# Skip projection moved to the message stage, first stage reordered, delta-rule inverse in place over four turns, mask and key scaling on GpSimd

## What was changed

- Node stage: the product with W_skip is taken out; the turned tile is stored to memory instead. TensorE turns tile t+1 before it projects tile t, and VectorE's order is moments, products, normalization, head sums.
- Message stage: loads the turned tiles, multiplies them by W_skip (the bias as a matmul of one row of ones), and stores the skip rows; 52 tiles before the exchange of the maxima across partitions, 28 after it. The blank fill of the aggregate table is issued by ScalarE.
- Route: four buffers of turned tile pairs instead of two.
- Delta rule: the matmul that adds a large negative number above the diagonal is dropped; instead GpSimd zeroes the masked half of the query product in each turn and of the inverse's block once in four turns. The inverse is made in place, in one array with the sign turned, in four turns instead of two. GpSimd scales the keys, behind both gathers. The running sums of the log decays are made once in four turns.

```diff
+            def normed(t, b, dve):
                 dve.wait_ge(*G.after(t, "rstd"))
-                dve.wait_ge(*T.after(t - 2, "xT"))
+                dve.wait_ge(*TT.after(t - 2, "xT"))
                 nc.vector.tensor_scalar(xn[:, b], x[:, b], mv[:, b, 0:1], rstd[:, b], ALU.subtract, ALU.mult).then_inc(*LN.done("xn"))
...
-            def scores(t, i, b, dve):
-                dve.wait_ge(*T.after(t, "skip"))
-                dve.wait_ge(*out.after(i, b, 1))
-                nc.vector.tensor_tensor(skip[:, b], p_s[b][0:TP, :], bskip[0:TP, :], ALU.add).then_inc(*V.done("skip"))
+            def products(t, b, dve):
                 dve.wait_ge(*S.after(t, "h"))
                 dve.wait_ge(*V.after(t - 1, "adst"))
                 nc.vector.tensor_tensor(prod[:, 0], row[:, b, ROW_H:ROW_W], att[0:TP, 0], ALU.mult).then_inc(*V.done("psrc"))
                 nc.vector.tensor_tensor(prod[:, 1], row[:, b, ROW_H:ROW_W], att[0:TP, 1], ALU.mult).then_inc(*V.done("pdst"))
+
+            def scores(t, i, b, dve):
                 dve.wait_ge(*V.after(t, "psrc"))
+                dve.wait_ge(*out.after(i, b, 1))
                 nc.vector.tensor_reduce(row[:, b, 0:H], heads(prod[:, 0]), AX.X, ALU.add).then_inc(*V.done("asrc"))
                 dve.wait_ge(*V.after(t, "pdst"))
...
-                norm(0, 0, 0, dve)
+                dve.wait_ge(weights, 48)
+                for b in range(2):
+                    moments(b, 0, b, dve)
+                    normed(b, b, dve)
                 for i in turns(dve, NT // 2 - 1):
-                    norm(i * 2 + 1, i, 1, dve)
-                    scores(i * 2, i, 0, dve)
-                    norm(i * 2 + 2, i + 1, 0, dve)
-                    scores(i * 2 + 1, i, 1, dve)
-                norm(NT - 1, NT // 2 - 1, 1, dve)
-                scores(NT - 2, NT // 2 - 1, 0, dve)
-                scores(NT - 1, NT // 2 - 1, 1, dve)
+                    for b in range(2):
+                        t = i * 2 + b
+                        moments(t + 2, i + 1, b, dve)
+                        products(t, b, dve)
+                        normed(t + 2, b, dve)
+                        scores(t, i, b, dve)
+                for b in range(2):
+                    products(NT - 2 + b, b, dve)
...
+                def transposes(t, b):
+                    pe.wait_ge(*LN.after(t, "xn"))
+                    pe.wait_ge(*ST.after(t - 2, "xT"))
+                    for c in range(KC):
+                        last = nc.tensor.transpose(p_t[b][:, c * TP:(c + 1) * TP], xn[:, b, c * P:(c + 1) * P], k["ident"][0:TP, 0:TP])
+                    last.then_inc(*TT.done("xT"))
+
+                def project(t, b):
+                    pe.wait_ge(*ST.after(t, "xT"))
+                    pe.wait_ge(*S.after(t - 2, "h"))
+                    for c in range(KC):
+                        last = nc.tensor.matmul(p_h[b][0:TP, :], xT[:, b, c], w[:, c], start=c == 0, stop=c == KC - 1)
+                    last.then_inc(*T.done("h"))
+
+                give_credit(pe, T, TT)
+                pe.wait_ge(weights, 48)
+                transposes(0, 0)
+                with pe.Fori(0, NT // 2 - 1) as i:
                     for b in range(2):
...
-                        for c in range(KC):
-                            last = nc.tensor.matmul(p_h[b][0:TP, :], xT[:, b, c], w[:, 0, c], start=c == 0, stop=c == KC - 1)
-                        last.then_inc(*T.done("h"))
-                        pe.wait_ge(*V.after(t - 2, "skip"))
-                        for c in range(KC):
-                            last = nc.tensor.matmul(p_s[b][0:TP, :], xT[:, b, c], w[:, 1, c], start=c == 0, stop=c == KC - 1)
-                        last.then_inc(*T.done("skip"))
+                        transposes(i * 2 + 1 + b, 1 - b)
+                        project(i * 2 + b, b)
+                transposes(NT - 1, 1)
+                for b in range(2):
...
+                sp.dma_start(w[:], a["L0_gnn_W_skip"].rearrange("(c p) n -> p c n", p=P)).then_inc(weights, 16)
...
+                def store(t):
+                    sp.wait_ge(*SK.after(t, "skip"))
+                    for part in PARTS:
+                        sp.dma_start(tile_rows(d["skip"], t, part), skip[part, t % 2]).then_inc(*skip_out.done(t % 2))
...
+                def skipped(t):
+                    act.wait_ge(*TK.after(t, "skip"))
+                    if t >= 2:
+                        act.wait_ge(*skip_out.after(t // 2 - 1, t % 2))
+                    nc.scalar.copy(skip[:, t % 2], p_k[t % 2][0:TP]).then_inc(*SK.done("skip"))
...
+                for t in range(FIRST):
+                    skipped(t)
+                act.wait_ge(*MV.after(0, "shifted"))
                 nc.scalar.activation(ex[:], e[:], ACT.Exp).then_inc(exps, 1)
                 nc.scalar.activation(loop[:], loop[:], ACT.Exp).then_inc(exps, 1)
+                for t in range(FIRST, NT):
+                    skipped(t)
 
             @block.tensor
...
+                def skip_rows(t):
+                    pe.wait_ge(*xT_in.after(t // NX, t % NX))
+                    pe.wait_ge(*SK.after(t - 2, "skip"))
+                    nc.tensor.matmul(p_k[t % 2][0:TP], k["ones"][0:1, 0:TP], bskip[:], start=True, stop=False)
+                    for c in range(KC):
+                        last = nc.tensor.matmul(p_k[t % 2][0:TP], xT[:, t % NX, c * TP:(c + 1) * TP], w[:, c], start=False, stop=c == KC - 1)
+                    last.then_inc(*TK.done("skip"))
...
+                nc.tensor.matmul(p_r[0:TP, 2 * TP:2 * TP + 1], k["ident"][0:TP, 1:TP + 1], dst1[:, 0:1], start=True, stop=True).then_inc(*MT.done("ids_across"))
+                pe.wait_ge(weights, 80)
+                for t in range(FIRST):
+                    skip_rows(t)
...
+                last.then_inc(*MT.done("maxima_across"))
+                for t in range(FIRST, NT):
+                    skip_rows(t)
...
         p_g = [m.ps(f"p_g{b}") for b in range(4)]
-        weights = m.sem("weights")
...
+                def shown(w):
+                    p, b = w.at(M), w.buf(M, 2)
+                    pool.wait_ge(*VL.after(p, "pm1"))
+                    held(pool, passed_pool)
+                    nc.gpsimd.affine_select(out=pm[:, b], in_=pm[:, b], pattern=[[0, H], [1, P]], compare_op=ALU.is_ge, fill=0.0, base=0, channel_multiplier=-1).then_inc(*GL.done("pm"))
+
+                def scaled_keys(w):
+                    p, b = w.at(M), w.buf(M, 2)
+                    pool.wait_ge(*VL.after(p, "exk"))
+                    pool.wait_ge(*xk_in.after(w.at(M, 2), b))
+                    pool.wait_ge(*TC.after(w.at(M - 2), "s"))
+                    held(pool, passed_pool)
+                    nc.gpsimd.tensor_tensor(heads(kd[:, b]), heads(xk[:, b, 0:DIM]), over_c(exk[:, b]), ALU.mult).then_inc(*GL.done("kd"))
+
+                def masked_lanes(w, ahead):
+                    g, odd = group(w, ahead), (w.t + ahead) // 4 % 2
+                    pool.wait_ge(lanes_in, g.of(16, 16))
+                    held(pool, passed_pool)
+                    nc.gpsimd.affine_select(out=lane[:, odd], in_=lane[:, odd], pattern=[[-1, TR], [1, TR]], compare_op=ALU.is_ge, fill=0.0, base=0, channel_multiplier=0).then_inc(*GX.done("masked"))
...
                     if w.begun(L):
                         gather_late(w)
-
+                    if w.begun(M):
+                        scaled_keys(w)
+                        shown(w)
+                    if w.t % 4 == 3 and w.begun(5):
+                        masked_lanes(w, 5)
...
-                def lanes(w, ahead, rows, first=False):
-                    g = group(w, ahead)
-                    if first:
-                        dve.wait_ge(*SX.after(g, "init"))
-                        diagonal = lane_x[:].rearrange("p i j -> p (i j)")[:, 0:TR * TR:TR + 1]
-                        nc.vector.memset(diagonal, 1.0).then_inc(*VX.done("diag"))
+                def lanes(w, ahead, rows):
+                    g, odd = group(w, ahead), (w.t + ahead) // 4 % 2
+                    y = lane[:, odd]
+                    if rows[0] == ROWS[0]:
+                        dve.wait_ge(*GX.after(g, "masked"))
+                        nc.vector.memset(y.rearrange("p j i -> p (j i)")[:, 0:TR * TR:TR + 1], -1.0).then_inc(*VX.done("diag"))
                     for j in rows:
                         n = TR - 1 - j
-                        part = lane_p[:, 0:n * j].rearrange("p (i c) -> p i c", c=j)
+                        part = lane_p[:, 0:n * j].rearrange("p (c i) -> p c i", i=n)
                         dve.wait_ge(*VX.after(g, "diag" if j == ROWS[0] else f"x{j - 1}"))
-                        nc.vector.tensor_tensor(part, lane_a[:, j, j + 1:TR].unsqueeze(2).to_broadcast([P, n, j]),
-                                                lane_x[:, j, 0:j].unsqueeze(1).to_broadcast([P, n, j]), ALU.mult).then_inc(*VX.done(f"p{j}"))
+                        nc.vector.tensor_tensor(part, y[:, j, j + 1:TR].unsqueeze(1).to_broadcast([P, j, n]),
```

(153 more changed lines are left out.)

322 lines of the change are left out of this document (158 added, 164 removed).

## The computation

```python
# graph layer (after a layer norm of x)
identity = x @ W_skip + b_skip                  # the skip path
h = (x @ W_gat).reshape(N, 8, 64)
a_src, a_dst = (h * att_src).sum(-1), (h * att_dst).sum(-1)
# softmax over each node's incoming edges (10000 edges and a loop for every node), weighted sum of h[src]
out = gelu(batch_norm(segment_sum(alpha * h[src], dst) + gat_bias)) + identity
# routed layer (after a layer norm): 2 of 4 experts for every token, 8 heads, one state S of 64 x 64 per expert and head
def step(S, x):
    S = S * exp(gt)
    delta = (vt - einsum('k,kv->v', kt, S)) * bt
    S = S + kt[:, None] * delta
    return S, einsum('k,kv->v', qt * scale, S)
# gated, normed, times Wo, plus the residual
```

## The kernel as it stood

| | |
|---|---|
| median of 3 runs | 6847.93 us (6827.55 to 6852.0) |
| profiled execution | 6824.76 us, span 6823.0 us |
| TensorE busy | 5367.3 us (79%) |
| VectorE busy | 3779.8 us (55%) |
| ScalarE busy | 2482.3 us (36%) |
| GpSimd busy | 2084.4 us (31%) |
| mean granted TensorE clock | 0.877 |

### Profiler output for the unedited kernel

How to read it: one execution, slowest core, us unless ns; L and a number is a source line. 1 busy time by engine, 2 the same in 40 slices (tenths; PEclk the granted TensorE clock), 3 DMA queues, 4 the chain that set the end, 5 groups by cost and what they waited for, 6 DMA issues and landing times. The chain is left out here.

```text
span 6823.0 us, 145400 instructions
## 1 busy us (share of the span) xinstructions
PE 5367.3 (79%) x46453; PEld 3557.9 (52%) x46453; DVE 3779.8 (55%) x8115; ACT 2482.3 (36%) x5794; POOL 2084.4 (31%) x1912
## 2 busy tenths in 40 slices
PE   6689910045799999468799999989998999999787
PEld 5344400011344444223577777777777777777433
DVE  5355511644566666400465656666666566656688
ACT  1111100011344444101554555555555555555322
POOL 4100055732466666353111111111111111111344
PEclk6899965589899999789888889899898999989899
DMA  1233353567555555586343434444444444444687
GB/s 31 85 93 93 94 150 89 141 184 207 158 159 165 161 164 158 78 79 112 99 111 106 116 105 114 109 111 123 112 115 111 120 111 111 121 109 114 184 237 221
DMA packets 971988, 863.53 MB, mean 127 GB/s; under 512 B 676270, under 2 KB 697523, under 8 KB 971266
## 3 DMA queue, kind: packets, MB, share of 16 engines
q1 hardware_dynamic: 826047, 573.73, 32.5%
q0 software_dynamic: 133024, 261.57, 14.3%
q10 hardware_dynamic: 12320, 20.49, 0.8%
HBM read 497.65 MB, written 357.01 MB: 125 GB/s over the span
## 5 line engine op out<-in xcount | busy, mean ns | idle before, releaser
L1269 PE MATMUL tokens_p_w<-tokens_w,tokens_xT 128*125 128x512 f32 x1920 | 859.3, 597 | 0.0
L1684 POOL DMA_INDIRECT delta_xv<-values,delta_idx_l x162 | 158.3, 977 | 2001.1 <-DVE delta_s L1731 2000.5
L1269 PEld LDWEIGHTS tokens_p_w<-tokens_w,tokens_xT 128*125 128x125 f32 x1920 | 348.9, 188 | 388.7 <-issue 388.5
L1761 DVE TENSOR_TENSOR delta_bm<-delta_e,delta_dec 128x512 f32<-128x512 f32 x338 | 216.0, 680 | 491.6 <-PE delta_e L1920 483.2
L1822 ACT ACTIVATE delta_dec<-delta_e,delta_xe 128x128 f32<-128x128 f32 x1352 | 385.7, 368 | 275.3 <-PE delta_e L1915 275.2
L1719 DVE TENSOR_TENSOR delta_lane_x<-delta_lane_x,delta_lane_p 128x30 f32<-128x30 f32 (+2 forms) x1230 | 409.0, 333 | 42.9
L1914 PE MATMUL delta_e<-delta_gb,all_before 128*128 128x512 f32 x676 | 426.7, 718 | 0.2 <-ACT delta_gb L1808 0.2
L1715 DVE TENSOR_TENSOR delta_lane_p<-delta_lane_a,delta_lane_x 128x30 f32<-128x30 f32 (+2 forms) x1230 | 405.0, 329 | 34.8
L1808 ACT ACTIVATE delta_gb<-all_at_or_after,delta_xe 128x128 f32<-128x128 f32 x1360 | 415.9, 392 | 13.0 <-DMA delta_xe<-keys,delta_idx_e 13.0
L1401 PE MATMUL route_p_g<-route_w,route_xT 128*125 128x512 f32 x640 | 318.0, 660 | 99.8 <-DMA route_xT<-xT 99.1
L1998 PE MATMUL delta_c<-delta_r,delta_U 128*128 128x64 f32 x2560 | 358.6, 299 | 33.4 <-DVE delta_r L1730 33.4
(11 more groups left out here) (357 smaller groups left out, 11639.5 us busy)
## 6 DMA issues: line engine op xcount, KB each, us to landing
o<-delta_o SPq DMA_DIRECT2D x160, 256.0 KB, 2.3
values<-tokens_row SPq DMA_DIRECT2D x80, 448.0 KB
within<-delta_bm SPq DMA_DIRECT2D x672, 32.0 KB, 1.7
delta_lane_a<-within SPq DMA_DIRECT2D x42, 512.0 KB
inv<-delta_lane_x SPq DMA_DIRECT2D x41, 512.0 KB, 2.7
invT<-delta_lane_t SPq DMA_DIRECT2D x41, 512.0 KB, 4.0
delta_U<-invT SPq DMA_DIRECT2D x648, 32.0 KB
xT<-tokens_xT SPq DMA_DIRECT2D x80, 250.0 KB, 2.7
```

The costliest lines, as they stand in the source:

```text
L1269: last = nc.tensor.matmul(p_w[j][b][0:TP, :], xT[:, b, c], w[:, j, c], start=c == 0, stop=c == KC - 1)
```

## On the chip

Change in run time: -5.8%.

The changed kernel takes 6449.43 us (median of 4 runs, 6410.13 to 6457.52), the kernel before 6837.74 us beside it: a ratio of 0.942, with a 95% interval of 0.938 to 0.946. The profiled execution's span is 6446.7 us at a mean granted clock of 0.907. The forecast was 6180 us with a range up to 6370, so the direction was right and the size was not: the two traces differ by 376 us, the forecast's sum was 665.

The account below looks back on a forecast made before the run. The prediction took TensorE to be near its limit in the node stage and delta rule: 6848 - 285 (node stage) + 20 (skip traffic) - 400 (delta rule), about 6180 us, range 6020 to 6370.

Parts of the forecast that it names:

- the forecast's sum: Whole kernel: 285 us saved in the node stage, 20 us added for skip traffic, 400 us saved in the delta rule.
- Node stage: 285 us forecast: Node stage: a tile falls from 8.4 us to about 4.8 us, saving about 285 us over 80 tiles.
- products in VectorE's wait for the root: Node stage: VectorE's 1.3 us wait for the root is filled by the products.
- Delta rule: 2.5 us a turn forecast: Delta rule: each turn of 18.7 us gets 2.5 us shorter, 400 us over 160 turns.
- the mask matmuls and the small sums: Delta rule, TensorE: mask matmuls and three quarters of three small sums go, about 1.4 us a turn overlapped.
- 0.4 us a turn at the inverse's end: Delta rule: 0.4 us taken off the gain, as the inverse finishes one turn later, close to its first use.
- The lift of the clock: Delta rule: fewer TensorE gaps raise the granted clock from 0.90, worth about 0.5 us a turn.
- The rival of the forecast: Delta rule: GpSimd's in-order queue delays gathers and update, turns of some 21 us, about 6950 us; slower had chance 0.03.
- Message stage: 20 us forecast: Message stage: skip work returns where TensorE was busy 37 of 341 us; 20 us charged for its traffic.

## Looking back

### Why the prediction had the direction right and the size wrong

**The main cause of the gain.** Of the 376 us between the two traces the delta rule gave 266, and the largest part of that which a run shows is the spreading: the inverse of the 32 x 32 blocks, shared by a group of four chunks, is done on VectorE over four turns instead of two, so VectorE hands TensorE its products in time. With the inverse put back into two turns, all else as changed, the kernel took 6612.32 us (median of four runs; a fifth took 6743.46) against 6449.43, and its delta rule 108 us longer in the trace of its fastest run. So the spreading carries between 108 and about 163 us. TensorE's waits for VectorE's masked decay product, over the delta rule's 159 turns, were 171.8 us before, 38.5 in the changed kernel and 110.3 with two turns. What brought the other 100 to 160 us of the delta rule no run shows alone. The rest of the net gain, read from the traces, is the node stage, 693 to 563 us with the skip matmuls moved; the message stage that takes them in gives 49 us back, and the stages of the tokens and the route save some 30.

**Node stage: 285 us forecast, 130 measured.** The forecast let TensorE (4.0 us) and VectorE (4.1 us) overlap at 4.8 us a tile. It added up each engine's work and did not follow the order of the waits. VectorE makes tile t's products before it normalizes tile t+2, TensorE turns t+2 before it projects t+1, and the products of t+1 need that projection: a loop of 6.9 us in which TensorE waits 2.7 us and VectorE 3.0. With the normalization ahead of the products and nothing else moved, a tile took 5.45 us and the kernel 6326.61 us. So the very fill that the forecast counted as a gain (products in VectorE's wait for the root) closed the loop. Without that fill the wait for the root is back at 1.25 us a tile, and even then a tile takes more than 4.8.

**Delta rule: 2.5 us a turn forecast, 1.7 measured.** Two terms failed.
- *TensorE's work taken away as time saved.* The forecast took about 1.4 us off each turn for the mask matmuls and the small sums. With the mask matmuls put back the kernel was not slower (6375.80 us in one run), and the turn that ends at the group's third chunk, where no long wait falls, took 15.4 us in both: with the matmuls TensorE waited 2.5 us for VectorE's rows instead of 26.9, and 67.4 instead of 79.4 for ScalarE (3250 to 5900 us). A 92% busy TensorE had looked like the bound; its work came off a turn whose length VectorE and ScalarE also set. The small sums were not put back.
- *The price of the inverse's new place.* The forecast charged 0.4 us a turn at the inverse's end, close to its first use, and nothing at its beginning. At the beginning its mask waits for blocks of which the last are stored in the same turn, VectorE waits for the mask, and the decay product behind it reaches TensorE late (3.21 us in one such turn; the clock was then 0.53 for 22 us). The turn that ends at the group's first chunk kept 20 us. With blocks of the group before in place of the late ones the delta rule took 80 us less (the kernel 6353.31 us), which is 0.5 us a turn, and TensorE's waits for that product fell from 35.0 us to 5.1. The end has a price too, of about the size charged: ScalarE's copy of the finished inverse waits for VectorE's last row, ahead of a copy that TensorE needs, and the turn that ends at the group's fourth chunk takes 17.4 us. It took 15.5 in a kernel without GpSimd's two sweeps (the passes that scale the keys and zero the masked half), 1.9 us less in one turn of four.

The lift of the clock that the forecast expected from fewer gaps, worth 0.5 us a turn, came to 0.90 to 0.91.

**The rival of the forecast.** GpSimd's queue was to hold up the gathers and the update until a turn took 21 us. It did not: in the changed kernel none of TensorE's listed waits is for GpSimd. GpSimd's sweeps do hold up VectorE's inverse (a row of 0.38 us took 2.83), but with the sweeps taken away the kernel took 6427.45 us in one run, no different, as VectorE then waited longer for the late blocks. What the sweeps would cost without those was not settled: with both taken away (6402.97 us) the mask still waited, for its load.

**Message stage: 20 us forecast, 49 measured.** The traffic was foreseen, too small; the queue was not. VectorE's waits for the gathers and the scatters grew from 261.7 and 55.6 us to 276.5 and 71.5, 31 us together. ScalarE now issues the fill of the aggregate table, and cannot copy skip rows meanwhile; TensorE's skip work stops for it, and the exchange of the maxima stands behind 52 skip tiles. First ScalarE and TensorE, then VectorE's wait (line, releaser, total us, times, longest):

```profile
763.64 65.65 ACTq L779 DMA_DIRECT2D agg<-edges_rows  x2
```

```profile
830.06 2.03 PE L796 MATMUL edges_p_k<-edges_bskip,all_ones 1*125 1x512 f32 x2 [45.30 <-ACT edges_skip L774]
```

```profile
DVE edges_apart L731 <- PE edges_p_b L812: 23.8, 1, 23.8
```

VectorE's wait for the exchange was 5.4 us before. That the traffic makes 31 and the exchange 18 of the 49 us is read from the traces; it was not tried by a run.

### What to carry to other kernels

- When work is taken off the busiest engine, follow one item through all engines in their program order: a loop of waits from one item to the next sets the time, whatever the busy sums say, and filling one wait can close such a loop.
- Place a step that waits for a late transfer behind the steps that the busiest engine needs, not ahead of them; the wait was paid twice here, once as itself and once in the clock after it.
- When a part is spread thinner, look at its first step as well as its last: it starts earlier, so its input may not be there yet.

### What the runs showed of the hardware

- A VectorE row operation with both inputs in SBUF took 2.83 us instead of 0.38 when two GpSimd sweeps (1.05 and 1.10 us) ran back to back in its time; it was not let in between them. The state's addition, with one input in PSUM, took 0.42 us beside the same sweeps (at 4459.41 us, the mask's sweep running from 4459.15 to 4460.25) as it does elsewhere. The Trainium skill, page "SBUF — State Buffer", section "Who interferes with whom", states that a VectorE instruction with two SBUF inputs contends with a GpSimd instruction that reads SBUF; this trace agrees.
- Issuing two transfers that fill the aggregate table (18.7 and 2.2 MB) held ScalarE's queue for 65.65 us, and all its computing with it.
- A wait of 3.2 us on TensorE was followed by 22 us at a granted clock of 0.53, with the engine busy 21.82 of them; the next 40 us were at 0.96.
